# A graph-attention and FP4 feed-forward kernel: the blocks of nodes pass singly from the merge to the quantiser, between the feed-forward matmuls of other blocks

## The edit

Merging is done by pairs of blocks, and the result is transposed where it lies. Up projection, residual, statistics and normaliser (with its power on GpSimd) are issued for single blocks, and from block 3 on between the feed-forward operations of earlier blocks; such blocks use PSUM bank 4 for both halves of the up projection. The loops are written out instruction by instruction. In the diff, lines that were taken out are shown only in part; they stand in the kernel above.

```diff
 SPAN = 6
-UP_BANKS = ((3, 4), (5, 6))
+UP_BANKS = ((5, 0), (6, 1), (5, 0)) + ((4, 4),) * (NB - 3)
 DOWN_BANKS = (0, 3)
-FIRST_BLOCKS = NB - 2
...
         merged = c1.take(NB, HID, parts=BN)
-        attended = c1.take(2, HID, parts=BN)
-        attendedT = c1.take(2, 2, BN)
+        attendedT = c1.take(NB, 2, BN)
...
-            for n, part in enumerate((slice(0, FIRST_BLOCKS), slice(FIRST_BLOCKS, NB))):
-                pool.wait_ge(f_var_ready, n + 1)
-                nc.gpsimd.tensor_tensor(r_y[:, part], r_a[:, part], r_half[:, part], ALU.pow).then_inc(f_power_ready, 1)
+            for b in range(NB):
+                one = slice(b, b + 1)
+                pool.wait_ge(f_var_ready, b + 1)
+                nc.gpsimd.tensor_tensor(r_y[:, one], r_a[:, one], r_half[:, one], ALU.pow).then_inc(f_power_ready, 1)
...
-            def attended_out(b, slot):
+            def attended_out(b):
                 act.wait_ge(attended_turned, b + 1)
...
+                nc.scalar.activation(attendedT[:, b, :, :], bank[7][:, 0:2 * BN].rearrange("p (c n) -> p c n", c=2),
                                      ACT.Copy).then_inc(attended_copied, 1)
 
-            attended_out(0, 0)
-            attended_out(1, 1)
-            with act.Fori(0, NB // 2 - 1) as i:
-                attended_out(2 * i + 2, 0)
-                attended_out(2 * i + 3, 1)
-
...
             def normalise(b):
-                nc.scalar.activation(f_y, x1[:, bass.ds(b, 1), :].rearrange("p a f -> p (a f)"), ACT.Identity,
-                                     bias=shift[:, bass.ds(b, 1)], scale=r_y[:, bass.ds(b, 1)]).then_inc(normed, 1)
+                act.wait_ge(norm_in, b + 1)
+                nc.scalar.activation(f_y, x1[:, b, :], ACT.Identity, bias=shift[:, b:b + 1],
+                                     scale=r_y[:, b:b + 1]).then_inc(normed, 1)
...
-            act.wait_ge(norm_in, 1)
+            attended_out(0)
+            attended_out(1)
             normalise(0)
+            for b in range(2, 5):
+                attended_out(b)
             below_x(0)
+            xqT_out(0)
             normalise(1)
-            xqT_out(0)
-            below_x(1)
-            act.wait_ge(norm_in, 2)
-            normalise(2)
-            gate_silu(0)
-            xqT_out(1)
-            below_h(0)
-            with act.Fori(0, NB - 3) as i:
-                b = i + 1
-                below_x(b + 1)
-                normalise(b + 2)
+            for b in range(NB):
+                if b + 1 < NB:
+                    below_x(b + 1)
                 gate_silu(b)
-                hqT_out(b - 1)
-                xqT_out(b + 1)
+                if b:
+                    hqT_out(b - 1)
                 below_h(b)
-            b = NB - 2
-            below_x(b + 1)
-            gate_silu(b)
-            hqT_out(b - 1)
-            xqT_out(b + 1)
-            below_h(b)
-            b = NB - 1
-            gate_silu(b)
-            hqT_out(b - 1)
-            below_h(b)
-            hqT_out(b)
+                if b + 1 < NB:
+                    xqT_out(b + 1)
+                if b + 2 < NB:
+                    normalise(b + 2)
+                if b + 5 < NB:
+                    attended_out(b + 5)
+            hqT_out(NB - 1)
...
-            link(nc.vector.tensor_tensor(merged.rearrange("p b (h d) -> p b h d", h=H),
-                                         xl_back[:, :, 0:HID].rearrange("p b (h d) -> p b h d", h=H),
-                                         own_p[:, :, :].unsqueeze(3).broadcast_to([BN, NB, H, D]),
-                                         ALU.mult))
-            for n in range(NB // 2):
-                done = nc.vector.tensor_tensor(merged[:, 2 * n:2 * n + 2, :], merged[:, 2 * n:2 * n + 2, :],
-                                               bank[n][0:BN, :].rearrange("p (b f) -> p b f", b=2), ALU.add)
...
+            def per_head_of(rows):
+                return rows.rearrange("p b (h d) -> p b h d", h=H)
+
+            def attend(n):
+
+                two = slice(2 * n, 2 * n + 2)
+                link(nc.vector.tensor_tensor(per_head_of(merged[:, two, :]), per_head_of(xl_back[:, two, 0:HID]),
+                                             own_p[:, two, :].unsqueeze(3).broadcast_to([BN, 2, H, D]), ALU.mult))
+                link(nc.vector.tensor_tensor(merged[:, two, :], merged[:, two, :],
+                                             bank[n][0:BN, :].rearrange("p (b f) -> p b f", b=2), ALU.add))
+                nc.vector.tensor_tensor(per_head_of(merged[:, two, :]), per_head_of(merged[:, two, :]),
+                                        self_score[:, two, :].unsqueeze(3).broadcast_to([BN, 2, H, D]),
                                         ALU.mult).then_inc(attended_ready, 1)
 
...
+            def first_residual(b, half):
+                dve.wait_ge(up_ready, 2 * b + half + 1)
+                row = x1[:, b, half * 512:half * 512 + 512]
+                nc.vector.tensor_tensor(row, row, bank[UP_BANKS[b][half]][0:BN, :], ALU.add).then_inc(x1_ready, 1)
+
+            def half_statistics(b, half):
+                dve.wait_ge(x1_ready, 2 * b + half + 1)
+                mark(nc.vector.bn_stats(stats[:, half, :], x1[:, b, half * 512:half * 512 + 512]))
+
+            def variance(b):
+                settle()
+                link(nc.vector.bn_aggr(mean_var[:, b, :], stats[:, :, :].rearrange("p a b -> p (a b)")))
+                nc.vector.tensor_scalar(r_a[:, b:b + 1], mean_var[:, b:b + 1, 1], 1e-5, None, ALU.add).then_inc(f_var_ready, 1)
+
+            def normaliser(b):
+                one = slice(b, b + 1)
+                dve.wait_ge(f_power_ready, b + 1)
+                link(nc.vector.scalar_tensor_tensor(r_t[:, one], r_y[:, one], r_a[:, one], r_y[:, one], ALU.mult, ALU.mult))
+                link(nc.vector.tensor_scalar(r_t[:, one], r_t[:, one], -0.5, 1.5, ALU.mult, ALU.add))
+                link(nc.vector.tensor_tensor(r_y[:, one], r_y[:, one], r_t[:, one], ALU.mult))
+                nc.vector.scalar_tensor_tensor(shift[:, one], mean_var[:, one, 0], -1.0, r_y[:, one], ALU.mult,
                                                ALU.mult).then_inc(norm_in, 1)
 
...
+            attend(0)
+            attend(1)
+            dve.wait_ge(x_back, 32)
+            first_residual(0, 0)
+            half_statistics(0, 0)
+            first_residual(0, 1)
+            half_statistics(0, 1)
+            variance(0)
+            attend(2)
+            normaliser(0)
+            first_residual(1, 0)
+            first_residual(1, 1)
             quantise_x(0)
-            first_residual(NB - 2, 0)
-            first_residual(NB - 1, 1)
-            normalisers(FIRST_BLOCKS, NB, 2)
-            quantise_x(1)
-            hidden(0)
-            with dve.Fori(0, NB - 2) as i:
-                own.enter(i, 2 * Q_LINKS)
-                b = i + 1
-                quantise_x(b + 1)
+            first_residual(2, 0)
+            first_residual(2, 1)
+            half_statistics(1, 0)
+            half_statistics(1, 1)
+            variance(1)
+            attend(3)
+            normaliser(1)
+            half_statistics(2, 0)
+            half_statistics(2, 1)
+            variance(2)
+            attend(4)
+            normaliser(2)
+            for b in range(NB):
+                if b + 1 < NB:
+                    quantise_x(b + 1)
+                if b + 3 < NB:
+                    first_residual(b + 3, 0)
+                    half_statistics(b + 3, 0)
                 hidden(b)
-                second_residual(b - 1)
-            own.leave(NB - 2)
-            hidden(NB - 1)
-            second_residual(NB - 2)
+                if b + 3 < NB:
+                    first_residual(b + 3, 1)
+                    half_statistics(b + 3, 1)
+                    variance(b + 3)
+                if b:
+                    second_residual(b - 1)
+                if b + 3 < NB:
+                    normaliser(b + 3)
             second_residual(NB - 1)
...
+            def turn_attended(b):
+                pe.wait_ge(attended_ready, b // 2 + 1)
+                if b:
+                    pe.wait_ge(attended_copied, b)
                 for c in range(2):
+                    last = nc.tensor.transpose(bank[7][:, c * BN:(c + 1) * BN], merged[:, b, c * P:(c + 1) * P],
                                                ident[0:BN, 0:BN])
                 last.then_inc(attended_turned, 1)
 
+            def project_up(b, half):
                 pe.wait_ge(attended_copied, b + 1)
+                for c in range(2):
+                    last = mm(bank[UP_BANKS[b][half]][0:BN, :], attendedT[:, b, c, :],
+                              wu_sb[:, c, half * 512:half * 512 + 512], start=(c == 0), stop=(c == 1))
+                last.then_inc(up_ready, 1)
 
...
             def turn_hq(b):
                 pe.wait_ge(hq_ready, b + 1)
+
+                pe.wait_ge(attended_copied, min(b + 6, NB))
...
+            pe.wait_ge(wu_in, 16)
+            turn_attended(0)
```

(87 more changed lines are left out.)

## The program it belongs to

```python
x = x + gnn(layernorm(x), edges, ...)           # its end: out = sum of alpha * xl[src] per node; out @ W_up (256 -> 1024)
x = x + ffn(layernorm(x)[None], ...)[0]

def fp4_linear(x, w):
    return einsum('bsk,nk->bsn', fp4_quant_dequant(x), fp4_quant_dequant(w))
def ffn(x, w_gate, w_up, w_down):               # 1024 -> 352 -> 1024
    gate = fp4_linear(x, w_gate)
    y = fp4_linear(x, w_up)
    return fp4_linear(silu(gate) * y, w_down)
```

## Baseline

| what | before |
|---|---|
| time, median of 3 runs | 662.84 us |
| the profiled execution's own time | 665.53 us |
| its span | 663.6 us |
| TensorE (PE) busy | 559.4 us, 84% |
| VectorE (DVE) busy | 524.0 us, 79% |
| ScalarE (ACT) busy | 173.3 us, 26% |
| GpSimd (POOL) busy | 180.8 us, 27% |
| mean granted TensorE clock | 0.933 of full |

### One profiled run, no edit

How to read it: one execution, slowest core, us unless ns; L and a number is a source line. 1 busy time by engine, 2 the same in 40 slices (tenths; PEclk the granted TensorE clock), 3 DMA queues, 4 the chain that set the end, 5 groups by cost and what they waited for, 6 DMA issues and landing times.

```text
span 663.6 us, 8750 instructions
## 1 busy us (share of the span) xinstructions
PE 559.4 (84%) x2264; PEld 389.9 (59%) x2265; DVE 524.0 (79%) x974; ACT 173.3 (26%) x407; POOL 180.8 (27%) x180
## 2 busy tenths in 40 slices
PE   1999596887887889993599999599668999999996
PEld 0788475666666667772278888343245555555552
DVE  5875858999988795666789999758799899999934
ACT  1012424444444344441300000010214222222210
POOL 0000577777777777760000000000100000000000
PEclk9999889889899879996589999889969899999999
DMA  9991435555455544330000089900000110000001
GB/s 239 247 252 57 120 105 151 158 152 158 144 156 143 137 118 124 108 96 1 0 0 0 0 199 202 311 0 0 1 0 0 31 32 31 31 31 31 31 31 62
DMA packets 33542, 61.19 MB, mean 92 GB/s; under 512 B 5103, under 2 KB 22124, under 8 KB 33522
## 3 DMA queue, kind: packets, MB, share of 16 engines
q1 hardware_dynamic: 25554, 38.85, 22.1%
q0 software_dynamic: 7968, 22.11, 12.3%
HBM read 50.20 MB, written 10.75 MB: 92 GB/s over the span
## 4 chain that ended last, share of the span: by engine, by line
PE 48%; DVE 28%; issue 11%; DMA 6%; ACT 4%; SPq 2%; DVEq 1%; POOL 0%; POOLq 0%; ACTq 0%
PE psum L1377 14%; PE psum L1469 8%; PE psum L1272 7%; PE psum L1278 6%; PE psum L1193 5%; DMA arena<-f_gu 4%; DVE msg L906 2%; DMA arena<-f_down 2%; DVE arena L784 2%; DVE arena L785 2%; DVE arena L776 2%; DVE q_max L773 2%; DVE arena L786 2%; DVE q_max L806 2%; DVE score L915 1%
## 5 line engine op out<-in xcount | busy, mean ns | idle before, releaser
L454 POOL DMA_INDIRECT arena<-xl_table,idx x166 | 174.2, 1049 | 63.1 <-issue 50.0
L1272 PE MATMUL psum<-xr_all,onehotT 125*128 x332 | 96.7, 416 | 36.2 <-ACT onehotT L523 25.6
L1451 PE MATMUL psum<-arena 128*125 128x352 f32 x320 | 98.2, 465 | 3.2 <-DVE arena L1084 2.5
L1377 PE MATMUL psum<-arena,scratch 128*125 (+1 forms) x332 | 92.0, 426 | 4.4 <-DVE arena L1032 4.4
L1272 PEld LDWEIGHTS psum<-xr_all,onehotT 125*128 125x128 f32 x332 | 59.3, 199 | 57.1 <-issue 49.7
L1278 PE MATMUL psum<-arena,slide 128*128 (+1 forms) x332 | 91.9, 401 | 0.0
L1451 PEld LDWEIGHTS psum<-arena 128*125 128x125 f32 x320 | 60.8, 191 | 41.0 <-issue 5.2
L906 DVE SCALAR_TENSOR_TENSOR msg<-psum,att_row 128x512 f32<-128x512 f32 x83 | 56.4, 679 | 33.4 <-PE psum L1278 33.3
L1278 PEld LDWEIGHTS psum<-arena,slide 128*128 128x128 f32 x332 | 66.6, 201 | 11.7
L1377 PEld LDWEIGHTS psum<-arena,scratch 128*125 128x125 f32 x332 | 50.2, 192 | 18.6 <-issue 6.1
L1032 DVE TENSOR_TENSOR arena<-arena,xr_all (+1 forms) x83 | 56.8, 684 | 0.0
(11 more groups left out here) (226 smaller groups left out, 705.2 us busy)
## 6 DMA issues: line engine op xcount, KB each, us to landing
arena<-xT SPq DMA_DIRECT2D x5, 1000.0 KB, 18.9
arena<-x SPq DMA_DIRECT2D x5, 896.0 KB
arena<-x SPq DMA_DIRECT2D x1, 4480.0 KB
out<-arena SPq DMA_DIRECT2D x10, 448.0 KB
arena<-gu_table SPq DMA_DIRECT2D x1, 2816.0 KB, 38.3
arena<-xl_table,idx POOLq DMA_INDIRECT x166, 2.8
arena<-f_gu SPq DMA_DIRECT2D x5, 512.0 KB, 4.5
gu_table<-arena SPq DMA_DIRECT2D x5, 512.0 KB, 4.0
```

Source lines behind the costliest of these rows:

```text
L454: nc.gpsimd.indirect_dma_start(out=gathered[:, s, :], out_offset=None, in_=xl_table[:, :], in_offset=bass.IndirectOffsetOnAxis(ap=idx[:, s ...
L1272: mm(bank[2 + 2 * slot + u][:, 0:ROW], onehotT[:, slot, u, :], xr_all[0:BN, bass.ds(columns[u], ROW)], start=True, stop=False)
L1377: mm(sums_all[:, bass.ds(columns[u], HID)], wide_onehot[:, slot, u, :], part(arena[:, :], ROW)[:, 0:HID], start=False, stop=True, skip_gro ...
L1451: last = mm(bank[5 + half][0:BN, 0:INTER], xqT[:, k, :], gu_sb[:, k, half * INTER:(half + 1) * INTER], start=(k == 0), stop=(k == KC - 1))
```

## Expected

The prediction took TensorE to bound the tail once block 0's gate and up begin, before and after the change. Its terms, -36 + 18 + 13, gave about -5 us: 657.5 us, with a range of 650 to 664.

## Measured

Faster: a run takes 0.93% less time than it did.

The changed kernel takes 657.0 us (median of four runs, 656.53 to 658.09), the kernel before 663.13 us beside it: a ratio of 0.9907 with an interval of 0.9887 to 0.9926. It is faster, by 6.1 us in the medians.

What follows compares the result with a forecast made beforehand.

Steps and rivals of the forecast that it cites:

- first term: Start of the tail: block 0 is let through at once, its gate and up starting near 453, 36 us earlier.
- The other two terms: Tail: up projections among feed-forward matmuls cost about 18 us; TensorE's waiting in the first two blocks costs 13 us.
- No work leaves: Feed-forward blocks: seven up projections, 3.5 us each plus transposes, move in and stretch the 16.18 us period to about 20.2.
- two reasons: First two blocks: VectorE held up by residuals, statistics, merges; one PSUM bank holding second projection; 13 us TensorE waiting.
- The other side: Mixed blocks: crossed VectorE and TensorE waits make them 22 us, not 20.2; time 666 us; slower given 0.14.

## Review

### Why the prediction had the time right and the source of the gain wrong

**The time.** 657.5 us was forecast and 657.0 us measured, but the sum came out partly by luck. Its first term fits: block 0's gate and up matmuls were to start 36 us earlier, and they start 33.8 us earlier (30.2 instead of 64.0 us behind the last reciprocal ahead of the merge, from which "the tail" is counted to the end). The other two terms are wrong in opposite ways. The up projections among the feed-forward matmuls were to cost 18 us, where seven blocks of 3.5 us would be 24.5. Waits of TensorE in the first two blocks were to cost 13 us. Measured, the way from the gate and up of block 2 to that of block 9 takes 128.0 us instead of 113.2, 14.7 more. From block 0 to block 2 it takes 44.95 us instead of 34.49, 10.5 more; but of these only 1.5 us are waiting (5.7 us against 4.2), and the other 9.0 are work: the projections of blocks 3 and 4 and half of block 5 lie there. So the projections cost about 24 us and the waits 1.5, where 18 and 13 were written. The measured parts sum to -33.8 + 14.7 + 10.5 = -8.6, the 8.7 us by which the profiled tail is shorter; the medians show 6.1.

**The main cause was not the one named.** The prediction took it that the order brings the gain, since block 0 no longer waits for eight other blocks. As the change issues it, it costs time. With the up projections put back ahead of all feed-forward matmuls and the other parts of the change kept (all pairs merged ahead, two PSUM banks a block), the kernel took 650.8 us, a ratio of 0.9804 (0.9766 to 0.9842) to the kernel before against 0.9907 (0.9887 to 0.9926) for the change. Merging all pairs ahead within the change's order (656.2 us) or a second bank for block 3 (657.3 us) doesn't bring that. The gain comes from the parts that the prediction passed over, and the change gives about 5.5 us of some 14 us back:

- Merging and scaling by pairs ahead of the block loop, alone in the old kernel (with TensorE's up loop written out for it and the two bank pairs exchanged): 658.2 us, the tail 7.0 us shorter. The first transposes start 2.7 instead of 7.0 us behind the reciprocal, and a block of up projection takes 3.66 instead of 4.13 us, as VectorE's scaling of the next block no longer stands between the projections.
- The written-out loops of VectorE and ScalarE, with fewer small VectorE operations and other PSUM banks: 4.3 us more of the tail. This is a difference of two runs and not a run of its own.
- Normalisers of single blocks: putting the grouped ones back into the faster order gave 653.8 us, 3.0 us more (the times' intervals overlap; the trace's tail is 2.9 us longer), since VectorE then waits behind the eighth block for GpSimd (1.79 us) and ScalarE (1.31 us).
- The order: 5.5 us lost in the tail. From its first transposes to the gate and up matmuls of block 9, TensorE waits 16.5 us in the change and 13.0 with the order put back, and is 2.1 us longer busy with the same matmuls. Part of this loss isn't the interleaving as such but one place in ScalarE's queue: with ScalarE rounding block 0 ahead of two copies, the interleaved kernel took 653.9 us, 0.9840 (0.9804 to 0.9875). Whether the interleaving without that wait still loses to 650.8 us is not shown, since the intervals overlap.

**The step that failed** in naming the source is "No work leaves", with the up stage of the kernel before taken as a fixed block that could only be moved. TensorE's work indeed stays. But that stage held waits: its chain was VectorE's, 4.13 us a block, where TensorE needs 3.65. Once these are gone the stage runs TensorE without a gap for 38 us (38.28 us busy of the 38.90 from 426.5 to 465.4), and there is nothing in it for an interleaving to fill. VectorE is as dense there (37.14 us), and in both orders the chain that ended last runs over VectorE for long: with the order put back until 475.92 us, where block 0's gate and up start, in the change from 447.58 to 490.06. What remains to be filled is the quantising of the first block, and the change doesn't fill it: TensorE waits 6.01 us for it, against 6.54 with the order put back, as only three blocks are projected ahead of it and the fourth is placed behind block 0's gate and up; no run projected more of them ahead.

**The waits of the first blocks.** The prediction named two reasons: VectorE held up by residuals, statistics and merges, and one PSUM bank for both halves of a block. The second is refuted for block 3: with two banks for it, gate and up of block 1 started 5.1 us earlier, block 2's at the same place (75.3 against 75.1), and the time stayed at 657.3 us. The first holds in so far as VectorE's queue sets the pace there: taking one wait of 1.86 us out of it, by having ScalarE round block 0 ahead of two copies, gave 653.9 us. The merges are not shown to be its burden: with all of them ahead of the first residual the time was 656.2 us, which the intervals can't tell from the change.

**The other side**, that waits between VectorE and TensorE would stretch the blocks with interleaved projections to 22 us, didn't come. They take 19.45 us, less than the 20.2 estimated, with TensorE busy in all of 77.60 us from 499.8 to 577.4. The waits of 0.15 to 0.19 us that stood ahead of the transposes of a quantised block in several blocks of the kernel before are gone there, and these transposes take 0.86 us of the chain instead of 1.07.

The Trainium skill, "Perfetto Trace Analysis", section "Optimization Strategy", says of kernels whose most-contended engine changes over time that performance may be improved by interleaving such regimes, in addition to optimising within each. Here the measurement doesn't bear that out: the interleaved order of the change is 5.5 us longer in the tail, since with its waits gone the first stage keeps TensorE busy (38.28 of 38.90 us) as the second does.

### What to carry to other kernels

Before two stages are interleaved, look at what sets the pace in each of them: a stage whose chain is another engine's waits may be made dense where it stands, and then has no gaps left to fill. When one change carries several parts, put the main idea back alone and keep the rest; here that was the fastest kernel of all. A forecast can meet the time and still have credited the wrong part, since the sum against the old kernel doesn't separate the parts; and two of its terms can be off by some 6 and 11 us in opposite ways.

### What the runs showed of the hardware

The price of short waits of TensorE can lie also behind them. In the change, behind 3.85 us of idling, half a block of up projection took 3.66 us at a granted clock of 0.51 (the 1.2 GHz level), where the other half, without a wait, took 1.88 us. In the kernel with ScalarE's copies moved, a wait of 3.04 us was followed by a granted clock of 0.50, and the profiled execution spent 3.1 us more on the half block and the gate and up behind it than the change did. But not every such wait costs: with all merges ahead of the first residual, TensorE waited 3.03 us at the same place and went on at a granted clock of 1.00, 1.98 us for the half block:

```profile
475.94 1.98 PE L1391 MATMUL psum<-arena 128*125 128x512 f32 x4 [3.03 <-DVE arena L1061]
```

So a wait saved on another engine may not show in a single profiled execution.

The up projection of block 0, shortly behind 4.50 us of idling, took 6.48 us in the change, at a granted clock of 0.55, for eight matmuls that take 3.60 us at full clock. The Trainium skill, "TensorE: Matmul & The Clock Gate", section "What's actually happening", has it that the throttled clock is the default state and activity releases it; these rows agree, as the projections behind run at the full clock (1.88 us a half block, 3.67 us a block).
